# A second buffer for the edge loop's further one-hots, and no drains on TensorE

### What is the reference?

```python
# three graph convolutions
h = jax.nn.relu(x @ Wp.T + bp)
agg = jax.ops.segment_sum(h[src], dst, num_segments=N)
cnt = jax.ops.segment_sum(jnp.ones((src.shape[0],), x.dtype), dst, num_segments=N)
agg = agg / jnp.maximum(cnt, 1.0)[:, None]
return agg @ Wl.T + bl + x @ Wr.T
# gated graph network
exp_e = jnp.exp(weighting_gate - m)
row_sum = jax.ops.segment_sum(exp_e, src, num_segments=n_nodes)
atten_e = exp_e / (row_sum[src] + 1e-06)
out0 = jax.ops.segment_sum(atten_e[:, None] * Mfeat[dst], src, num_segments=n_nodes)
out1 = jax.ops.segment_sum(atten_e[:, None] * Mfeat[src], dst, num_segments=n_nodes)
```

### What does the change do?

The further one-hots get two buffers side by side, and a register on each engine that flips between 0 and 1280 elements says which one is next. The loop bodies read it with a bass expression; VectorE is given two credits at the start instead of one. Two small arrays move behind others in the arena. TensorE's drain at a block's end becomes a matmul of 2 columns into unused columns of the block's third bank, which carries the signal that the block is complete. TensorE's drain at a unit's end goes, with its semaphore: who waited for it now waits for the signal that the last product of the unit gives anyway.

```diff
+UNIT_LAST = ([None, None, None, ("wo", NT - 1), ("fd", NT - 1)]
...
-        more = [gr(NT * 64, TP).bitcast(BF16) for _ in range(MORE)]
-        iota_s = gr(NT * 64).bitcast(I16)
-        srcx = gr(NCP, TP)
+        more = arena[0:TP, _g[0]:_g[0] + 2 * NT * 64].bitcast(BF16)
+        gr(NT * 64)
...
+        def products_done(eng, u):
+            if u < 3:
+                eng.wait_ge(dn_full, DJ[(("q", 11), ("k", NT - 1), ("v", NT - 1))[u]] + 1)
+            else:
+                eng.wait_ge(mx_full, MJ[UNIT_LAST[u]] + 1)
...
+            side = pe.alloc_register("pe_side")
+            pe.reg_mov(side, 0)
...
-                def visit(buffer, c, start):
+                def visit(part, c, start):
                     for t in range(NT):
                         last = pe.matmul(ps[:, 3 * (b % 2) + t // 4, 128 * (t % 4):128 * (t % 4) + 128],
-                                         lhsT=buffer[:, 128 * t:128 * t + 128], rhs=pre_flat[:, bass.ds(c * 128, 128)],
+                                         lhsT=part(t), rhs=pre_flat[:, bass.ds(c * 128, 128)],
                                          start=(start and t % 4 == 0), stop=False, skip_group_check=True)
...
                 with pe.Fori(lo + VIS, hi, MORE) as c:
-                    for i in range(MORE):
-                        pe.wait_ge(more_ready, pe.snap(mores) + 1)
-                        visit(more[i], c + i, False).then_inc(more_used, 1)
-                        pe.reg_add(mores, mores, 1)
-                pe.drain().then_inc(blk_full, 1)
+                    at_side = pe.snap(side, min_val=0, max_val=128 * NT)
+                    pe.wait_ge(more_ready, pe.snap(mores) + 1)
+                    visit(lambda t: more[:, bass.ds(at_side + 128 * t, 128)], c, False).then_inc(more_used, 1)
+                    pe.reg_add(mores, mores, 1)
+                    pe.reg_alu(side, side, 128 * NT, ALU.bitwise_xor)
+                pe.matmul(ps[0:2, 3 * (b % 2) + 2, 256:258], lhsT=pre_flat[:, 0:2], rhs=pre_flat[:, 0:2], start=False,
+                          stop=False, skip_group_check=True).then_inc(blk_full, 1)
...
-            dve.sem_inc(more_used, MORE)
+            dve.sem_inc(more_used, 2)
...
                 with dve.Fori(lo + VIS, hi, MORE) as c:
-                    for i in range(MORE):
-                        dve.wait_ge(more_used, dve.snap(mores) + 1)
-                        one_hot(more[i], c + i, b).then_inc(more_ready, 1)
-                        dve.reg_add(mores, mores, 1)
+                    at_side = dve.snap(side, min_val=0, max_val=128 * NT)
+                    dve.wait_ge(more_used, dve.snap(mores) + 1)
+                    one_hot(more[:, bass.ds(at_side, 128 * NT)], c, b).then_inc(more_ready, 1)
+                    dve.reg_add(mores, mores, 1)
+                    dve.reg_alu(side, side, 128 * NT, ALU.bitwise_xor)
...
             def unit_done():
                 n.unit += 1
-                pe.drain().then_inc(w_used, 1)
```

More of the change, by code:

```diff
@@ L159 @@
 MJ = {name: j for j, name in enumerate(MIX)}
+UNIT_LAST = ([None, None, None, ("wo", NT - 1), ("fd", NT - 1)]
+             + [(f"{w}{l}", NT - 1) for l in range(3) for w in (("wp", "wr", "wl") if l else ("wr", "wp", "wl"))]
+             + [(f"d{e}", NT - 1) for e in range(E0)]
+             + [("q", 11), ("k", 11), ("v", NT - 1), ("g", NT - 1), ("p", NT - 1), ("hd", NT - 1), ("sd", NT - 1)])
 class Counts:
@@ L431, in program @@
         hbf = [gr(NCH, TP).bitcast(BF16).rearrange("p (c two) -> p c two", two=2) for _ in range(2)]
+        iota_s = gr(NT * 64).bitcast(I16)
+        srcx = gr(NCP, TP)
         assert _g[0] <= AT_ZERO
@@ L475, in program @@
         w_ready = sem("w_ready")
-        w_used = sem("w_used")
         rows_loaded = sem("rows_loaded")
@@ L2352, in graph_pe @@
                     pe.wait_ge(oh_ready, VIS * b + i + 1)
-                    visit(oh[i], lo + i, i == 0).then_inc(oh_used, 1)
+                    visit(lambda t: oh[i][:, 128 * t:128 * t + 128], lo + i, i == 0).then_inc(oh_used, 1)
                 with pe.Fori(lo + VIS, hi, MORE) as c:
-                    for i in range(MORE):
-                        pe.wait_ge(more_ready, pe.snap(mores) + 1)
-                        visit(more[i], c + i, False).then_inc(more_used, 1)
-                        pe.reg_add(mores, mores, 1)
-                pe.drain().then_inc(blk_full, 1)
+                    at_side = pe.snap(side, min_val=0, max_val=128 * NT)
[5 more added lines that the diff above has]
+                          stop=False, skip_group_check=True).then_inc(blk_full, 1)
                 if b == 0:
@@ L2634, in graph_dve @@
             dve.reg_mov(mores, 0)
+            side = dve.alloc_register("dve_side")
+            dve.reg_mov(side, 0)
             def one_hot(buffer, c, b):
@@ L2749, in split_high @@
                 if u:
-                    act.wait_ge(w_used, u)
+                    products_done(act, u - 1)
                 act.activation(wH[unit_slot(u)], wraw, ACT.Copy).then_inc(unit_high, 1)
@@ L2906, in _ @@
                         sp.wait_ge(staged_out[i], 16 * NT)
-                    sp.wait_ge(w_used, 3)
+                    products_done(sp, 2)
                     for t in range(NT):
@@ L2959, in _ @@
             store_rows(0)
-            sp.wait_ge(w_used, len(UNITS) - 1)
+            products_done(sp, len(UNITS) - 2)
             load_bank(0, 6)
@@ L2968, in _ @@
             sp.wait_ge(mx_full, MJ[("su", 5)] + 1)
-            sp.wait_ge(w_used, len(UNITS))
+            products_done(sp, len(UNITS) - 1)
             for e in range(0, E, 2):
@@ L3031, in _ @@
                 else:
-                    pool.wait_ge(w_used, u - 1)
+                    products_done(pool, u - 2)
                 if u in (5, 9, 12, 15):
@@ L3286, in fetch_w1 @@
                 elif q:
-                    dve.wait_ge(w_used, len(UNITS))
+                    products_done(dve, len(UNITS) - 1)
                 else:
```

### What did one profiled run look like?

How to read it: one execution, slowest core, us unless ns; L and a number is a source line. 1 busy time by engine, 2 the same in 40 slices (tenths; PEclk the granted TensorE clock), 3 DMA queues, 4 the chain that set the end, 5 groups by cost and what they waited for, 6 DMA issues and landing times.

```text
span 1549.7 us, 24167 instructions
## 1 busy us (share of the span) xinstructions
PE 1431.0 (92%) x9041; PEld 1200.5 (77%) x9041; DVE 1022.3 (66%) x1835; ACT 486.5 (31%) x918; POOL 328.0 (21%) x208
## 2 busy tenths in 40 slices
PE   5798987888999999999999899999899999989898
PEld 4787777776788877887887778887687879768797
DVE  7878777878983585249636666666626463665687
ACT  4423111131231221113013423324522520444575
POOL 1000002135303003101300122131111402304686
PEclk9999999898999999999999999999999999999999
DMA  5212223342132002001100101001000094616743
GB/s 169 75 56 95 96 95 135 133 146 92 60 125 80 28 1 75 28 0 67 61 28 1 55 28 55 28 28 55 27 28 28 31 251 103 243 46 209 202 94 45
DMA packets 52285, 123.96 MB, mean 80 GB/s; under 512 B 8561, under 2 KB 28936, under 8 KB 45038
## 3 DMA queue, kind: packets, MB, share of 16 engines
q1 hardware_dynamic: 19200, 74.15, 14.4%
q10 hardware_dynamic: 23117, 38.00, 7.7%
q0 software_dynamic: 9856, 10.28, 3.6%
HBM read 92.87 MB, written 40.22 MB: 86 GB/s over the span
## 4 chain that ended last, share of the span: by engine, by line
PE 75%; DVE 11%; DMA 5%; ACT 3%; issue 3%; POOL 1%; DVEq 1%; ACTq 0%; SPq 0%; PEldq 0%; PEld 0%; POOLq 0%
PE ps L666 9%; PE ps L667 9%; PE ps L668 9%; PE ps L2346 6%; PE ps L720 4%; PE ps L722 4%; PE ps L677 4%; PE ps L678 4%; PE ps L679 4%; PE ps L3160 3%; DMA arena<-d_kv 3%; PE ps L1017 2%; PE ps L2251 2%; DVE XL L1517 1%; PE ps L2253 1%
## 5 line engine op out<-in xcount | busy, mean ns | idle before, releaser
L666 PE MATMUL ps<-wslot,XH 128*125 128x512 f32 (+1 forms) x520 | 203.2, 391 | 6.6 <-DVE XL L1517 5.0
L667 PE MATMUL ps<-wslot,XH 128*125 128x512 f32 (+1 forms) x520 | 202.0, 388 | 0.0
L668 PE MATMUL ps<-wslot,XL 128*125 128x512 f32 (+1 forms) x520 | 201.7, 388 | 0.0
L3041 POOL CAST wslot<-arena 128x2048 fp32r<-128x2048 f32 x25 | 47.6, 1905 | 694.9 <-PEq L3128 352.8
L677 PE MATMUL ps<-XH,wslot 128*128 128x500 f32 (+1 forms) x336 | 123.1, 366 | 14.6 <-DVE XL L1517 7.6
L2346 PE MATMUL ps<-arena 125*128 x1330 | 96.6, 228 | 29.9 <-DVE arena L2637 21.8
L720 PE MATMUL ps<-CTr,Hhi 125*128 125x500 f32 (+1 forms) x360 | 122.2, 354 | 0.8 <-issue 0.8
L666 PEld LDWEIGHTS ps<-wslot,XH 128*125 128x125 f32 x520 | 97.2, 187 | 32.2 <-DVE XL L1517 5.9
L678 PE MATMUL ps<-XH,wslot 128*128 128x500 f32 (+1 forms) x336 | 122.0, 363 | 0.0
L679 PE MATMUL ps<-XL,wslot 128*128 128x500 f32 (+1 forms) x336 | 121.1, 361 | 0.0
L1522 DVE TENSOR_TENSOR arena<-ps,arena 125x512 f32<-125x512 f32 x140 | 91.4, 685 | 44.1 <-PE ps L668 43.4
(11 more groups left out here) (469 smaller groups left out, 3067.1 us busy)
## 6 DMA issues: line engine op xcount, KB each, us to landing
arena<-in_units SPq DMA_DIRECT2D x29, 1024.0 KB, 4.8
arena<-in_units SPq DMA_DIRECT2D x8, 2048.0 KB, 8.3
d_w<-arena ACTq DMA_DIRECT2D x10, 625.0 KB
d_wt<-arena ACTq DMA_DIRECT2D x10, 625.0 KB, 4.1
rows<-in_rows ACTq DMA_DIRECT2D x22, 256.0 KB, 3.8
d_kv<-V SPq DMA_DIRECT2D x20, 250.0 KB
arena<-d_kv SPq DMA_DIRECT2D x20, 250.0 KB
arena<-d_wt ACTq DMA_DIRECT2D x2, 2187.5 KB
```

The lines of the kernel that those rows point to most:

```text
L666: pe.matmul(o, lhsT=xh[:, k, s], rhs=H4[:, k, 0:nw], start=k == 0, stop=False, skip_group_check=True)
L667: pe.matmul(o, lhsT=xh[:, k, s], rhs=L4[:, k, 0:nw], start=False, stop=False, skip_group_check=True)
L668: last = pe.matmul(o, lhsT=xl[:, k, s], rhs=H4[:, k, 0:nw], start=False, stop=k == K - 1, skip_group_check=True)
```

### How long did it take before?

| what | value |
| --- | --- |
| time, median of 3 runs | 1545.96 us (1545.82 to 1550.25) |
| time of the profiled execution | 1551.38 us |
| its span | 1549.7 us |
| PE busy | 1431.0 us (92%) |
| PEld busy | 1200.5 us (77%) |
| DVE busy | 1022.3 us (66%) |
| share of PE in the chain that ended last | 75% |
| line 2346, matmuls of the visits, busy | 96.6 us, x1330, 228 ns mean of one; 29.9 us idle before |
| line 2637, one-hots, busy | 71.8 us, x133; 45.8 us idle before |
| DVE busy in 59 to 120, 120 to 180, 180 to 240 us | 44.02, 50.22, 41.68 us |

### Did it help?

Change in run time: +0.70%.

The changed kernel takes 1555.74 us (median of 8 runs, 1549.29 to 1564.63) against 1545.89 us for the kernel before (8 runs, 1540.86 to 1550.25). The ratio is 1.0070, with a 95% interval of 1.0049 to 1.0091: slower by 0.7%, where 1.4% faster was forecast.

What follows compares the result with a forecast made beforehand. TensorE was taken to bound the first two thirds of the edge loop. Second buffer 7 us, block-end drains 8.5 and 2, unit-end drains 6 sum to 23.5 us; 21 were taken off, giving 1525 us, range 1509 to 1541.

Steps and rivals of the forecast that it cites:

- What hides the register work: Further visits in the edge loop: TensorE's sequencer runs 0.96 us ahead at a block's end, hiding about 0.6 us a visit.
- the likeliest case: Whole kernel: 21 us off, to 1525 us; chance 0.85 for faster by over 0.3%.
- The strongest way to the other side: Edge loop: the lead doesn't hide 53 visits' register work, 34 us against 23.5 won, 1556 us; slower by over 0.3%: 0.07.
- The second buffer: Second further visits in the edge loop: early one-hots remove about nine stops before 224 us, some 0.8 us each: 7 us.
- Those of the later blocks: Edge loop after 224 us: blocks wait for transfers of keys and values, so little is won; 2 us added.
- The drains: Drains at block ends in the edge loop and 29 unit ends outside: 8.5 us before 224 us, 2 later, 6 outside.
- The price of 0.32 us for a block's end: Block ends in the edge loop: 0.38 us per drain less 0.06 for the small matmul; 8.5 us for 27 blocks.
- The units' ends: 29 drains outside the edge loop: 0.3 us each, but several precede VectorE waits that stay, so 6 us.

### Why was the prediction wrong?

**The main cause.** With two buffers behind a register, each of the ten matmuls of a further visit needs a register operation of its own for its address. TensorE's sequencer does them one after the other between the matmuls, and TensorE waits for it. Shown by three runs: with the ten register addresses alone, everything else as before, the kernel took 1576.5 us against 1546.6 (29.8 more); with the whole change but fixed addresses, chosen by one branch for a visit, it took 1520.0 us instead of the change's 1555.7; with the drains' removal alone 1533.9. So the change is a gain of about 27 us with a loss of about 36 us on top, and the loss is the addressing. By an estimate from the granted clock of every run, at most 9.5 us of the 36 came through a lower clock, and the rest is TensorE's wait for its sequencer.

**What hides the register work: the step that failed.** The prediction said that one operation for ten matmuls may become ten, and then that TensorE's sequencer runs 0.96 us ahead at a block's end, so that about 0.6 us of a visit's register work would be hidden; the likeliest case carried no cost for it. The ten operations came: 690 register operations in place of 213 in the visits, at 46 ns each in the median. The lead did not carry them. Three things were overlooked:

- A lead is spent once. The first further visit of a block lives off it and takes 0.93 to 1.18 us instead of 0.72. The second finds nothing left: it starts 1.76 us after the first one and its matmuls stand 0.128 us apart, as the register operations do, where fixed addresses give 0.057. With the branch in place of the addresses, the second visit's weight loads start 0.83 us after the first's (80.11 to 80.94).
- The operations of the loop itself were not counted. Three more single ones of 36 ns came with each turn (53 x 0.108 = 5.7 us), and the 93 operations of the loop's head and end rose from 47 to 103 ns in the median (5.2 us). The address operations are 53 x (10 x 46 - 64) ns = 21.0 us more, and the count of the visits takes 10 ns less. By the recorded durations that is some 31 us more on TensorE's sequencer, 0.59 us for a visit. It takes longer than its durations: single operations of 32 to 36 ns at a turn's end start 0.09 to 0.10 us apart.
- The clock was left out. Behind some of the slow second visits (at 84, 108, 139 and 204 us) the granted clock was 0.53 to 0.58 over 3.5 to 4 us, and some ten products stood 0.43 us apart instead of 0.23, 2 us each time. Behind seven of the 13 it stayed at 1.00, and it did so too behind the first slow visit of the kernel with two buffers, register addresses and all drains; what decides is not shown. Over whole runs the kernels with register addresses had the lower clock: medians of 0.969 to 0.9705, against 0.975 to 0.977 for those with fixed ones. With the most taken off that the clock can have cost (span times clock), the addresses alone cost 19.1 us of the 29.8, the change stands 26.3 us above the kernel with the branch instead of 35.8, and 1.8 us above the kernel before, by runs of two sets, instead of some 10. So the clock carried about a third of the loss at the most, and the rest is the sequencer's own. The Trainium skill says in "TensorE: Matmul & The Clock Gate", section "What's actually happening", that the gate lets through half or all of the clock according to how busy TensorE has been of late; the trace agrees so far as products 0.43 and 0.23 us apart are its two levels.

The first of these agrees with what the Trainium skill has in "Perfetto Trace Analysis", section "Sequencer Loop": one sequencer reads the instructions in turn, pushes those for the engine into a queue and executes control instructions itself. By that rule every register operation keeps back the matmul behind it as soon as the queue is empty, which the 1.76 us before the second visit show, and the register operations and matmuls of that visit, which both start 0.124 us apart.

**The strongest way to the other side.** The prediction gave it as 1556 us: 53 visits with ten more operations of 64 ns, not hidden, 34 us against 23.5 won. This is what happened, and 1555.7 was measured. The mechanism was right, but that the number came out within 1 us is luck in part: 26.7 us were won and not 23.5, and 35.8 lost and not 34. The operations were 46 ns instead of 64, but more came with them, they took longer than their durations, and the clock added up to 9.5 us. The chance of 0.07 for slower was far too small: the only evidence for the hiding was a lead of 0.96 us, to be set against 0.64 us of register work, with no room for a second visit.

**The second buffer: right in kind, too small in size.** The prediction took 7 us from nine stops of 0.8 us. With fixed addresses it is worth 13.9 us (1533.9 with the drains gone and one buffer, 1520.0 with two). TensorE's idle time before a visit that VectorE ends falls from 29.9 to 10.9 us between these two. There are 13 second visits. Seven and not nine lie before 224 us in the kernel before, with a stop of 0.86 us each, which is 6 us. Those of the later blocks, which the prediction left out as waiting for transfers, count too. With register addresses and the drains in place two buffers were worth nothing: ratios of 1.0189 with two and 1.0185 with one.

**The drains: near in sum, wrong inside it.** 16.5 us were forecast (8.5 and 2 in the loop, 6 outside), and 12.7 measured with the drains' removal alone. The price of 0.32 us for a block's end was mis-sized: there the step from the last visit to the next product shrank from 0.84 to 0.75 us only, as the small matmul starts late itself and the first product behind it still takes 0.50 us. Forty ends at 0.09 us are 3.6 us. The visits spanned 6.3 us less (249.3 against 255.6 us), and 4.4 us less with half of the time busy at the lower clock taken off, so the two agree within 1 us. The units' ends were worth more than the 6 us forecast: behind the loop, where the kernels differ only by the 26 drains at units' ends and who waits for them, the three kernels with them took 1208 to 1211 us by the same estimate, and the three without them 1200 to 1203. That is 8 us, or 0.3 us for a drain, the prediction's own price before it took some off. With register addresses and two buffers the drains' removal took the ratio from 1.0189 to 1.0070, some 18 us, against 12.7 us with fixed ones; that a drain costs more there because it empties the queue is likely, but no run shows it by itself.

### What carries over to other kernels?

Count register operations for each instruction of the inner body, not for each turn of the loop: an address that is the same for ten matmuls costs one, ten offsets from one register cost ten, and matmuls of 128 columns, 57 ns apart here, leave no room for them. To switch between two buffers, branch once to two bodies with fixed addresses; a form with one operation for all matmuls was not tried here. Where a forecast says that a cost hides behind a lead, compare the lead with the cost of all turns that follow before the queue fills again, and give the other outcome a fair chance.

### What did the runs show of the hardware?

- A register operation for an address takes 46 ns in the median and slows a stream of 128-column matmuls from 57 to 128 ns each, so more than by its own length. In its section "Back-to-back issue gap", the Trainium skill's "TensorE: Matmul & The Clock Gate" puts the sustained pace of such pairs of weight load and matmul at about 81 ns; with fixed addresses 57 ns was measured here, and the measurement decides.
- A branch to one of two bodies took one or two operations of 76 to 387 ns, 0.27 us for a visit together, and TensorE's idle time before these visits that is put down to "issue" was 2.2 us in the whole loop.
- A matmul of 2 columns in place of the drain at a block's end gained 0.09 us there. A drain at a unit's end was worth some 0.3 us, an estimate from the part of the kernel behind the loop, 8 us for 26 of them.
- TensorE's granted clock fell from 1.00 to 0.56 behind one slow visit of 1.37 us with 0.82 us of idle before it, and stayed at 1.00 behind the same visit, as slow, in the kernel with the same buffers and addresses and all drains. With register addresses and no drains it fell behind six of 13 such visits.
